# A fused transformer block on one core: a new order of the attention items on three engines, and three edits at the first and last items of a layer

## Chip, core and metric

The kernel runs on one core of a Trainium2 chip. The metric is the device time of one execution in microseconds (us). Engines: PE is TensorE, DVE is VectorE, ACT is ScalarE, POOL is GpSimd, SP is SyncE, which only issues DMAs here. Each engine runs its own list of instructions in order, and they meet by semaphores.

## What is computed

Two sequences of 1024 tokens with 256 features go through a cross attention, a ternary feed forward, a second cross attention, and then six "local" layers, which run from about 435 us to the end. One local layer is:

```python
for i in range(DEPTH):                       # 6
    x = attn_layer(shift_tokens(x), Wqkv[i], q_scale[i], k_scale[i], Wo[i]) + x
    x = ffn_layer(shift_tokens(x), ln_g[i], ln_b[i], W1[i], b1[i], W2[i], b2[i]) + x

def attn_layer(x, Wqkv, qs, ksc, Wo):        # 16 heads of 64
    q, k, v = split(x @ Wqkv)
    q, k = l2norm(q) * qs, l2norm(k) * ksc
    q = q * cos * scale + rotate_half(q) * sin * scale
    k = k * cos / scale + rotate_half(k) * sin / scale
    ...                                      # each window of 64 sees itself and the one before
    return softmax(8 * q @ k.T + mask) @ v @ Wo
```

## The kernel before

**Items.** A local layer's attention works in items: one tile of 128 tokens of one of the two sequences. A layer has 8 tiles, so 16 items, numbered here 0 to 15; `item.seq` alternates. After them comes the feed forward, tile by tile. On each engine a function `step(previous, item, following, second)` is written out by hand: it does the scores, softmax and values of `item`, the projections, rotation and norms of `following`, the transposed input of `second` (two items on) and the output product of `previous`. In item 0 there is no previous, in item 14 no second, in item 15 no following. Nothing but this written order and the semaphores sets the order of work.

**An item on PE.** Query projection of the next item (`query_or_key(0, following)`, 12 matmuls into `pairs[0]`), `turn_k(item)` (8 transposes of the item's own finished keys, `rot1`, L1905), half of the next values, the transposed input, the scores of both halves (8 heads each, into `pairs[1]` and `pairs[2]`), key projection of the next item (into `pairs[0]` again), `turn(1, probs[:, 0])` (half 0 of the probabilities transposed), the other half of the values, `values(item, 0)` (L1962), `turn(2, probs[:, 1])`, half of the output product of the previous item, `values(item, 1)`, `turn_q(following)` (from `rot0`), the rest of the output product, and `turn(1, values_sum)`, the transposed output of this item.

**The softmax.** `lower_scores` on DVE takes the maximum (`top`, L1461) and subtracts it (`probs`, L1464), for each half. `exponentials` (L1719) on ACT is the exp, PE transposes, `copy_probsT` (L1724) on ACT brings the transposed half from PSUM to SBUF, and `values` on PE waits for that copy.

**Norm and rotation of the next item's queries (0) and keys (1).** `square(i)` on ACT (L1670, from `pairs[0]` to `work`), `times_sin(i)` (L1424, L1426) and `times_cos(i)` (L1435) on DVE from `pairs[0]`, `sum_squares(i)` on DVE (a sum, L1450, and a small maximum, L1453), `seed_norms(i)` on ACT (L1679, L1681), and on POOL, in `rotate_tile`: `add_rotated` (`rot<-rot,sin_part`, L1308), `refine_norms` (four small operations, L1297 to L1303) and `scale_by_norms` (`rot<-rot,inverse`, L1315), which releases `turn_k` or `turn_q` by `normed[i]`. POOL's order for a sequence is add 0, refine 0, scale 0, refine 1, add 1, scale 1. `times_sin` waits for `squared[i]`, so DVE reads the product only when ACT has read it; `turn_q` waits for `cos_done[1]`, as it overwrites that product. For item 0's keys DVE does the addition (`add_first_keys`, L1441).

**The end of an item.** `values_out` on DVE (L1474 to L1482) divides by the sums; PE transposes the result, ACT copies it (`oT_hi`, L1815), DVE takes the rest (`split_oT`, L1496), and the output product of the next item's step waits for that.

**The last item.** Meanwhile the first tile of the feed forward is made ready: ACT copies the weights (`w1_hi`), POOL makes their rests in three pieces (L1369), PE transposes the normalised rows, and `split_xnT` on DVE (L1584) makes their rest, on which `hidden_chunk(0)` on PE waits.

Of the kernel before, what the change touches and what calls it, by code (L numbers as in the profile page):

```python
# [30 lines left out]
SEQS = 2  # L31
# [903 lines left out]
def local_layers(nc, stream, ident, early, attn_w, ffn_w, rope_tables, depth, kept, out):  # L935
# [12 lines left out]
    with counters, ctx:  # L948
# [325 lines left out]
        def _(pool):  # L1274
# [59 lines left out]
            def run_layer(layer, final):  # L1334
                layer_tiles = (layer * TILES + 1)
                def rotate_tile(t, before, adds_first_keys=True):
# [3 lines left out]
                    for seq in range(SEQS):  # L1340
                        add_rotated(0, seq, this)
                        pool.wait_ge(seeded[0][seq], this)
                        refine_norms(0, seq, norms_before)
                        scale_by_norms(0, seq, this, norms)
                        pool.wait_ge(seeded[1][seq], this)
                        refine_norms(1, seq, norms_before)
                        if seq or adds_first_keys:
                            add_rotated(1, seq, this)
                        scale_by_norms(1, seq, this, norms)

                rotate_tile(0, layer_tiles, adds_first_keys=False)
                for t in range(1, TILES):
                    rotate_tile(t, layer_tiles + t)

# [5 lines left out]
                def start(before, this):  # L1360
# [5 lines left out]
                    for f in FORDER[::2]:  # L1366
                        lo, raw, hi = [part.rearrange("p (c s n) -> p c s n", c=KC, s=2)[:, :, :, f * FS:min(FF, f * FS + 2 * FS)]
                                       for part in (w1_lo_cols[:, :], fw[:, 0:W1_COLS], w1_hi_cols[:, :].bitcast(F32))]
                        pool.tensor_tensor(lo, raw, hi, ALU.subtract).then_inc(w1_lo_done, 1)  # L1369

# [36 lines left out]
        def _(dve):  # L1407
# [30 lines left out]
            def add_first_keys(item):  # L1438
# [80 lines left out]
            def run_layer(layer, final):  # L1519
# [28 lines left out]
                def start(first, second):  # L1548
                    times_cos(1, first, None, pairs[2])
                    add_first_keys(first)  # L1550

                def step(previous, item, following, second):
# [7 lines left out]
                    lower_scores(item, 0, last)  # L1560
                    if following:
# [3 lines left out]
                    if not following:  # L1565
                        split_xnT(layer_tiles + 1, first_xnT)
                    lower_scores(item, 1, last)
                    if following:
                        times_sin(1, following, item)
                        sum_squares(1, following)  # L1570
                        times_cos(1, following, item)
# [77 lines left out]
        def _(act):  # L1649
# [104 lines left out]
            def run_layer(layer, final):  # L1754
# [22 lines left out]
                def step(previous, item, following, second):  # L1777
# [18 lines left out]
                    if following:  # L1796
                        keep_past(item)
                    if following:
                        seed_norms(0, following)
                        square(1, following, item)  # L1800
                    copy_probsT(item, 0, last)
                    exponentials(item, 1)
# [72 lines left out]
        def _(pe):  # L1875
# [112 lines left out]
            def run_layer(layer, final):  # L1988
# [34 lines left out]
                def step(previous, item, following, second):  # L2023
# [36 lines left out]
                    if previous:  # L2060
# [5 lines left out]
                        output(previous, 0, 2)  # L2066
                    pe.wait_ge(probsT_copied[1][seq], this)
                    values(item, 1).then_inc(o_ready[1][seq], 1)
                    if following:
                        pe.wait_ge(cos_done[1][following.seq], following.this)  # L2070
                        turn_q(following)
                    if previous:
# [265 lines left out]
```

## Time and profile before

| | |
|---|---|
| median of 3 runs | 3170.23 us (3169.7 to 3172.63) |
| the profiled execution | 3171.47 us, span 3169.7 us |
| PE busy | 2992.1 us, 94% |
| DVE, ACT, POOL busy | 2204.6, 1726.9, 1309.4 us (70%, 54%, 41%) |
| mean granted clock of PE | 0.988 of the full 2.4 GHz |
| third local layer: attention items, feed forward | about 1357 to 1697 us, then to about 1800 us |

The span runs from the first to the last instruction of the profiled execution; its own time is 1.8 us more. All times of the trace are us from the span's start. Busy shares are means over all stages.

### The profile page before, as it was taken

How to read it: one execution, taken by the hardware profiler on the slowest of the kernel's cores; microseconds unless marked ns; L12 is line 12 of the kernel's file. 1: busy time of each engine (PE TensorE's matmuls, PEld its weight loads, DVE VectorE, ACT ScalarE, POOL GpSimd, SP SyncE). 2: the span in 40 equal slices, each digit the busy share in tenths (PEclk: the TensorE clock that was granted, in tenths of full speed). 3: DMA queues.
4: the chain of work that ended last, by engine and by line, in shares of the span. 5: the costliest groups of instructions: out<-in, count | busy, mean ns of one | idle time of the engine just before them, and what ended most of it. 6: DMA issues, size and time to landing. Idle time of an engine off the chain costs nothing.

```text
span 3169.7 us, 76747 instructions
## 1 busy us (share of the span) xinstructions
PE 2992.1 (94%) x31034; PEld 2616.3 (83%) x31034; DVE 2204.6 (70%) x3496; ACT 1726.9 (54%) x2719; POOL 1309.4 (41%) x1665
## 2 busy tenths in 40 slices
PE   7867969999999999999999999999999999999999
PEld 6646858888988888988888988879888889888889
DVE  6685757776577776677775677775677765777765
ACT  4565545555555555555555555555555555555554
POOL 1022344544344544254443344453345443445440
PEclk9998989999999999999999999999999999999999
DMA  3100010001110002110002200012100011100011
GB/s 136 41 1 6 17 52 21 20 19 53 56 49 20 19 22 61 46 50 20 19 20 75 61 21 20 19 41 61 55 21 19 20 53 55 49 20 19 22 35 51
DMA packets 84410, 115.80 MB, mean 37 GB/s; under 512 B 12876, under 2 KB 70746, under 8 KB 80730
## 3 DMA queue, kind: packets, MB, share of 16 engines
q1 hardware_dynamic: 71130, 67.98, 7.1%
q10 hardware_dynamic: 12928, 42.91, 5.3%
q8 instruction: 247, 4.05, 0.5%
q14 instruction: 105, 0.86, 0.1%
HBM read 55.93 MB, written 4.19 MB: 19 GB/s over the span
## 4 chain that ended last, share of the span: by engine, by line
PE 56%; DVE 16%; issue 6%; ACT 4%; POOL 3%; SPq 1%; DMA 1%; DVEq 0%; ACTq 0%; POOLq 0%
PE pair L1905 11%; DVE top L1461 7%; PE pair L2010 4%; PE pair L2012 4%; PE pair L2011 4%; DVE probs L1464 3%; DVE sums L1450 3%; PE pair L1962 3%; ACT probs L1719 3%; PE pair L1889 3%; PE pair L1891 3%; PE pair L1890 3%; PE pair L1946 3%; PE small L1911 3%; PE small L1913 3%
## 5 line engine op out<-in xcount | busy, mean ns | idle before, releaser
L1308 POOL TENSOR_TENSOR rot<-rot,sin_part 128x1024 f32<-128x1024 f32 x186 | 443.3, 2383 | 445.1 <-DVE rot L1435 445.1
L1719 ACT ACTIVATE probs<-probs 128x1024 f32<-128x1024 f32 x192 | 203.3, 1059 | 320.2 <-DVE probs L1464 320.2
L1315 POOL TENSOR_TENSOR rot<-rot,inverse 128x1024 f32<-128x1024 f32 x192 | 365.9, 1906 | 21.3 <-POOL rot L1308 0.4
L2010 PE MATMUL pair<-x_hi,w_hi 128*114 128x256 f32 (+1 forms) x1152 | 330.4, 287 | 4.7 <-DVE x_lo L1584 4.7
L2012 PE MATMUL pair<-x_hi,w_lo 128*114 128x256 f32 (+1 forms) x1152 | 324.9, 282 | 0.0
L2011 PE MATMUL pair<-x_lo,w_hi 128*114 128x256 f32 (+1 forms) x1152 | 323.9, 281 | 0.0
L1889 PE MATMUL pair<-wqkv_hi,x_hi 128*128 128x512 f32 x720 | 300.2, 417 | 2.4 <-DVE x_lo L1491 2.4
L1891 PE MATMUL pair<-wqkv_hi,x_lo 128*128 128x512 f32 x720 | 283.5, 394 | 0.0
L1890 PE MATMUL pair<-wqkv_lo,x_hi 128*128 128x512 f32 x720 | 281.6, 391 | 0.0
L1670 ACT ACTIVATE work<-pair 128x1024 f32<-128x1024 f32 x186 | 189.3, 1018 | 166.2 <-PE pair L1891 165.9
L1461 DVE TENSOR_REDUCE top<-pair 128x8 f32<-128x1024 f32 x192 | 234.1, 1219 | 54.6 <-PE pair L1947 54.6
L1724 ACT ACTIVATE probsT<-pair 128x1024 f32<-128x1024 f32 x192 | 196.6, 1024 | 123.5 <-PE pair L1905 123.5
L1297 POOL TENSOR_TENSOR newton<-inverse 128x16 f32<-128x16 f32 x192 | 47.5, 247 | 516.6 <-ACT inverse L1681 516.6
L1962 PEld LDWEIGHTS pair<-V,probsT 128*64 128x64 f32 x3072 | 193.7, 138 | 73.5 <-issue 52.9
L1962 PE MATMUL pair<-V,probsT 128*64 128x65 f32 x3072 | 217.9, 224 | 23.4 <-ACT probsT L1724 23.4
L1464 DVE TENSOR_TENSOR probs<-pair,top 128x1024 f32<-128x1024 f32 x192 | 235.1, 1224 | 6.6
L1435 DVE TENSOR_TENSOR rot<-pair,layer_tables 128x1024 f32<-128x1024 f32 x192 | 233.4, 1216 | 0.0
L1911 PE MATMUL small<-wo_hi,oT_hi 128*128 128x256 f32 x768 | 229.7, 299 | 0.0
L1424 DVE TENSOR_TENSOR sin_part<-pair,layer_tables 128x512 f32<-128x512 f32 x192 | 131.7, 686 | 139.7 <-ACT work L1670 139.7
L1850 ACT ACTIVATE work<-pair,fw 114x256 f32<-114x256 f32 (+1 forms) x288 | 133.0, 470 | 173.1 <-PE pair L2012 173.1
L1905 PE MATMUL pair<-ident,probs 128*128 128x128 f32 x1536 | 204.5, 276 | 23.7 <-ACT probs L1719 14.3
L1450 DVE TENSOR_REDUCE sums<-work 128x16 f32<-128x1024 f32 x186 | 224.8, 1208 | 0.0
(264 smaller groups left out, 9079.6 us busy)
## 6 DMA issues: line engine op xcount, KB each, us to landing
V<-V ACTq DMA_DIRECT2D x96, 260.0 KB, 2.9
probs<-in_attn_w SPq DMA_DIRECT2D x30, 512.0 KB, 3.5
fw<-in_ffn_w ACTq DMA_DIRECT2D x6, 2140.0 KB, 9.2
xs<-stream SPq DMA_DIRECT2D x192, 64.0 KB
xs<-stream SPq DMA_DIRECT2D x192, 63.5 KB
attn_rest<-in_attn_w SPq DMA_DIRECT2D x6, 1152.0 KB, 5.3
layer_tables<-in_rope SPq DMA_DIRECT2D x6, 1024.0 KB, 5.8
bit_raw<-in_bit_w SPq DMA_DIRECT2D x3, 1024.0 KB, 6.9
```

The lines of the kernel that those rows point to most:

```text
L1308: pool.tensor_tensor(rot[i][:], rot[i][:], sin_part[i][:], ALU.add).then_inc(rotated[i][seq], 1)
L1315: pool.tensor_tensor(rot[i][:], rot[i][:], inv.to_broadcast([P, HEADS, HD]), ALU.mult)\
L1461: dve.tensor_reduce(top[:, cols], scores, AXIS_X, ALU.max).then_inc(top_ready[half][seq], 1)
L1464: dve.tensor_tensor(probs[:, half], scores, top[:, cols].rearrange("p (h o) -> p h o", o=1) .to_broadcast([P, HALF, P]), ALU.subtract).the ...
L1889: mm(out, hi[:, c, :], w_hi[:, c, :], start=(c == 0), stop=False)
L1890: mm(out, hi[:, c, :], w_lo[:, c, :], start=False, stop=False)
L1891: final = mm(out, lo[:, c, :], w_hi[:, c, :], start=False, stop=(c == KC - 1))
L1905: final = tr(pairs[g][:, c // 4, (c % 4) * P:(c % 4 + 1) * P], rows[:, c * P:(c + 1) * P], ident[:])
L1962: mm(out[0:WINDOW, :], probsT[half][:, at, 0:WINDOW], V[seq][1 - b][:, head, :], start=True, stop=True)
L2010: mm(out, w1_hi[:, c, at:at + n], x_hi[:, c, :, :], start=(c == 0), stop=False)
L2011: mm(out, w1_hi[:, c, at:at + n], x_lo[:, c, :, :], start=False, stop=False)
L2012: last = mm(out, w1_lo[:, c, at:at + n], x_hi[:, c, :, :], start=False, stop=(c == KC - 1))
```

## The change

Five things change. On ACT, `copy_probsT(item, 0)` and `exponentials(item, 1)` come ahead of `seed_norms(0)` and `square(1)` of the next item. On DVE, both halves are lowered ahead of `sum_squares(0)` and `split_xT`, and `times_cos(1)` comes ahead of `sum_squares(1)`. For item 15's keys, DVE does the addition of the rotated parts in item 14 (`add_keys`, the former `add_first_keys`), and POOL leaves it out. On PE, in item 0 alone, `turn_q(following)` comes ahead of `values(item, 1)`. On POOL, a wait for `split_xnT` stands behind each piece of the weights' rests.

```diff
--- before.py
+++ after.py
@@ -1333,7 +1333,7 @@
 
             def run_layer(layer, final):
                 layer_tiles = (layer * TILES + 1)
-                def rotate_tile(t, before, adds_first_keys=True):
+                def rotate_tile(t, before, vector_adds=None):
                     this = (before + 1)
                     norms_before = (before * NORM_OPS)
                     norms = (this * NORM_OPS)
@@ -1344,13 +1344,15 @@
                         scale_by_norms(0, seq, this, norms)
                         pool.wait_ge(seeded[1][seq], this)
                         refine_norms(1, seq, norms_before)
-                        if seq or adds_first_keys:
+                        if seq != vector_adds:
                             add_rotated(1, seq, this)
                         scale_by_norms(1, seq, this, norms)
 
-                rotate_tile(0, layer_tiles, adds_first_keys=False)
-                for t in range(1, TILES):
+
+                rotate_tile(0, layer_tiles, vector_adds=0)
+                for t in range(1, TILES - 1):
                     rotate_tile(t, layer_tiles + t)
+                rotate_tile(TILES - 1, layer_tiles + TILES - 1, vector_adds=SEQS - 1)
 
                 def inverse_stds(before, this):
                     for seq in range(SEQS):
@@ -1367,6 +1369,8 @@
                         lo, raw, hi = [part.rearrange("p (c s n) -> p c s n", c=KC, s=2)[:, :, :, f * FS:min(FF, f * FS + 2 * FS)]
                                        for part in (w1_lo_cols[:, :], fw[:, 0:W1_COLS], w1_hi_cols[:, :].bitcast(F32))]
                         pool.tensor_tensor(lo, raw, hi, ALU.subtract).then_inc(w1_lo_done, 1)
+
+                        pool.wait_ge(xnT_split, this)
 
                     inverse_stds(this, second)
                     lead = 4 * DIM
@@ -1435,7 +1439,7 @@
                 dve.tensor_tensor(rot[i][:], product, cos.to_broadcast([P, HEADS, HD]), ALU.mult)\
                     .then_inc(cos_done[i][item.seq], 1)
 
-            def add_first_keys(item):
+            def add_keys(item):
 
                 dve.wait_ge(cos_done[1][item.seq], item.this)
                 dve.tensor_tensor(rot[1][:], rot[1][:], sin_part[1][:], ALU.add).then_inc(rotated[1][item.seq], 1)
@@ -1547,7 +1551,7 @@
 
                 def start(first, second):
                     times_cos(1, first, None, pairs[2])
-                    add_first_keys(first)
+                    add_keys(first)
 
                 def step(previous, item, following, second):
                     last = item.before if item.seq == 0 else item.this
@@ -1558,17 +1562,19 @@
                         times_sin(0, following, item)
                         times_cos(0, following, item)
                     lower_scores(item, 0, last)
+                    if not following:
+                        split_xnT(layer_tiles + 1, first_xnT)
+                    lower_scores(item, 1, last)
                     if following:
                         sum_squares(0, following)
                     if second:
                         split_xT(second)
-                    if not following:
-                        split_xnT(layer_tiles + 1, first_xnT)
-                    lower_scores(item, 1, last)
                     if following:
                         times_sin(1, following, item)
+                        times_cos(1, following, item)
                         sum_squares(1, following)
-                        times_cos(1, following, item)
+                    if following and not second:
+                        add_keys(following)
                     if not following:
                         second_tile = (layer_tiles + 1)
                         statistics(second_tile, (layer_tiles + 2))
@@ -1795,11 +1801,11 @@
                     exponentials(item, 0)
                     if following:
                         keep_past(item)
+                    copy_probsT(item, 0, last)
+                    exponentials(item, 1)
                     if following:
                         seed_norms(0, following)
                         square(1, following, item)
-                    copy_probsT(item, 0, last)
-                    exponentials(item, 1)
                     copy_probsT(item, 1, last)
                     if not following:
                         keep_past(item)
@@ -2064,12 +2070,14 @@
                             pe.wait_ge(attn_added[seq], item.before)
                         pe.wait_ge(wo_lo_done, layer + 1)
                         output(previous, 0, 2)
+                    if not previous:
+                        pe.wait_ge(cos_done[1][following.seq], following.this)
+                        turn_q(following)
                     pe.wait_ge(probsT_copied[1][seq], this)
                     values(item, 1).then_inc(o_ready[1][seq], 1)
-                    if following:
+                    if previous:
                         pe.wait_ge(cos_done[1][following.seq], following.this)
                         turn_q(following)
-                    if previous:
                         output(previous, 1, 2)
                     pe.wait_ge(o_normed[seq], this)
                     turn(1, values_sum.rearrange("p h d -> p (h d)"), oT_ready[seq])
```

The rows below are the lists of instructions in program order, with the buffers' numbers; the line numbers in the changed file are 4 or 6 higher. First ACT, in an item of the middle (item 1 of the first local layer), from `exponentials` of half 0 on: `probs` are the scores on their way to probabilities, `work` the squares. Before:

```order
L1719 ACTIVATE probs<-probs 128x1024
L1714 ACTIVATE kT1<-kT1 128x8x64
L1679 ACTIVATE inverse0<-sums0 128x16
L1681 ACTIVATE inverse0<-inverse0 128x16
L1670 ACTIVATE work<-pair0 128x1024
L1724 ACTIVATE probsT<-pair1 128x1024
L1719 ACTIVATE probs<-probs 128x1024
L1724 ACTIVATE probsT<-pair2 128x1024
```

With the change:

```order
L1725 ACTIVATE probs<-probs 128x1024
L1720 ACTIVATE kT1<-kT1 128x8x64
L1730 ACTIVATE probsT<-pair1 128x1024
L1725 ACTIVATE probs<-probs 128x1024
L1685 ACTIVATE inverse0<-sums0 128x16
L1687 ACTIVATE inverse0<-inverse0 128x16
L1676 ACTIVATE work<-pair0 128x1024
L1730 ACTIVATE probsT<-pair2 128x1024
```

The copy from `pair1` and the second exp moved ahead of the two seed operations and the square. Next DVE in the same item, from the first `lower_scores` to the norms of the next item's keys. Before:

```order
L1461 TENSOR_REDUCE top<-pair1 128x8
L1464 TENSOR_TENSOR probs<-pair1,top 128x1024
L1450 TENSOR_REDUCE sums0<-work 128x16
L1453 TENSOR_TENSOR sums0<-sums0,smallest 128x16
L1491 TENSOR_TENSOR x_lo<-small1,x_hi 128x2x128
L1461 TENSOR_REDUCE top<-pair2 128x8
L1464 TENSOR_TENSOR probs<-pair2,top 128x1024
L1424 TENSOR_TENSOR sin_part1<-pair0,layer_tables 128x16x32
L1426 TENSOR_TENSOR sin_part1<-pair0,layer_tables 128x16x32
L1450 TENSOR_REDUCE sums0<-work 128x16
L1453 TENSOR_TENSOR sums0<-sums0,smallest 128x16
L1435 TENSOR_TENSOR rot1<-pair0,layer_tables 128x1024
```

With the change:

```order
L1465 TENSOR_REDUCE top<-pair1 128x8
L1468 TENSOR_TENSOR probs<-pair1,top 128x1024
L1465 TENSOR_REDUCE top<-pair2 128x8
L1468 TENSOR_TENSOR probs<-pair2,top 128x1024
L1454 TENSOR_REDUCE sums0<-work 128x16
L1457 TENSOR_TENSOR sums0<-sums0,smallest 128x16
L1495 TENSOR_TENSOR x_lo<-small1,x_hi 128x2x128
L1428 TENSOR_TENSOR sin_part1<-pair0,layer_tables 128x16x32
L1430 TENSOR_TENSOR sin_part1<-pair0,layer_tables 128x16x32
L1439 TENSOR_TENSOR rot1<-pair0,layer_tables 128x1024
L1454 TENSOR_REDUCE sums0<-work 128x16
L1457 TENSOR_TENSOR sums0<-sums0,smallest 128x16
```

The rows of `pair2` moved ahead of the sums of the queries' squares and of `x_lo`, and `rot1`, the cosine product of the keys, moved ahead of the sums of their squares. Last, DVE in item 14 from `times_sin` of item 15's keys to the first row of `values_out`. Before:

```order
L1424 TENSOR_TENSOR sin_part1<-pair0,layer_tables 128x16x32
L1426 TENSOR_TENSOR sin_part1<-pair0,layer_tables 128x16x32
L1450 TENSOR_REDUCE sums1<-work 128x16
L1453 TENSOR_TENSOR sums1<-sums1,smallest 128x16
L1435 TENSOR_TENSOR rot1<-pair0,layer_tables 128x1024
L1474 RECIPROCAL rden<-pair1 128x14
L1475 RECIPROCAL rden<-pair2 128x2
```

With the change:

```order
L1428 TENSOR_TENSOR sin_part1<-pair0,layer_tables 128x16x32
L1430 TENSOR_TENSOR sin_part1<-pair0,layer_tables 128x16x32
L1439 TENSOR_TENSOR rot1<-pair0,layer_tables 128x1024
L1454 TENSOR_REDUCE sums1<-work 128x16
L1457 TENSOR_TENSOR sums1<-sums1,smallest 128x16
L1445 TENSOR_TENSOR rot1<-rot1,sin_part1 128x1024
L1478 RECIPROCAL rden<-pair1 128x14
L1479 RECIPROCAL rden<-pair2 128x2
```

Here too the cosine product moved up, and the addition `rot1<-rot1,sin_part1` is new between the sums and `values_out`; it is gone from POOL's list at that place.

## Rows read from the trace of the kernel before

**Rows 1.** The page's clock slices.
```profile
PEclk9998989999999999999999999999999999999999
```

**Rows 2.** Waits of PE: line, releaser, total, times, longest.
```profile
PE pair L1962 <- ACT probsT L1724: 23.4, 90, 1.1
PE pair L1905 <- POOL rot L1315: 17.3, 12, 1.8
```

**Rows 3.** Timeline of PE, one item: start, duration, line, tiles.
```profile
1419.30 0.28 PE L1905 MATMUL pair<-ident,rot 128*128 128x128 f32 x1
...
1427.03 1.03 PE L1905 MATMUL pair<-ident,probs 128*128 128x128 f32 x8
...
1440.41 0.27 PE L1905 MATMUL pair<-ident,rot 128*128 128x128 f32 x1
```

**Rows 4.** Timeline of ACT, same item.
```profile
1425.75 1.06 ACT L1719 ACTIVATE probs<-probs 128x1024 f32<-128x1024 f32 x1 [3.14 <-DVE probs L1464]
1426.72 0.61 ACT L1714 ACTIVATE kT<-kT 128x512 f32<-128x512 f32 x1
1427.24 0.20 ACT L1679 ACTIVATE inverse<-sums 128x16 f32<-128x16 f32 x1
...
1427.59 1.01 ACT L1670 ACTIVATE work<-pair 128x1024 f32<-128x1024 f32 x1
1428.50 1.02 ACT L1724 ACTIVATE probsT<-pair 128x1024 f32<-128x1024 f32 x1
...
1433.45 0.22 ACT L1679 ACTIVATE inverse<-sums 128x16 f32<-128x16 f32 x1
```

**Rows 5.** Timeline of DVE, same item.
```profile
1428.55 1.22 DVE L1464 TENSOR_TENSOR probs<-pair,top 128x1024 f32<-128x1024 f32 x1
1429.70 0.68 DVE L1424 TENSOR_TENSOR sin_part<-pair,layer_tables 128x512 f32<-128x512 f32 x1
...
1430.89 1.21 DVE L1450 TENSOR_REDUCE sums<-work 128x16 f32<-128x1024 f32 x1
1432.13 0.17 DVE L1453 TENSOR_TENSOR sums<-sums,smallest 128x16 f32<-128x16 f32 x1
...
1434.62 0.25 DVE L1474 RECIPROCAL rden<-pair 128x14 f32<-128x14 f32 x1 [1.18 <-PE pair L1964]
...
1435.94 0.28 DVE L1482 TENSOR_TENSOR attn_rest<-pair,rden 128x128 f32<-128x128 f32 x1
```

**Rows 6.** Timeline of POOL, same item.
```profile
1433.99 0.22 POOL L1297 TENSOR_TENSOR newton<-inverse 128x16 f32<-128x16 f32 x1 [3.13 <-ACT inverse L1681]
...
1435.07 2.40 POOL L1308 TENSOR_TENSOR rot<-rot,sin_part 128x1024 f32<-128x1024 f32 x1
1437.61 1.91 POOL L1315 TENSOR_TENSOR rot<-rot,inverse 128x1024 f32<-128x1024 f32 x1
```

**Rows 7.** Timeline of PE, first and last items of this layer.
```profile
1356.59 0.30 PE L1905 MATMUL pair<-ident,rot 128*128 128x128 f32 x1 [1.11 <-POOL rot L1315]
...
1377.06 0.27 PE L1905 MATMUL pair<-ident,rot 128*128 128x128 f32 x1
...
1651.61 0.27 PE L1905 MATMUL pair<-ident,rot 128*128 128x128 f32 x1
1672.07 0.30 PE L1905 MATMUL pair<-ident,rot 128*128 128x128 f32 x1 [1.84 <-POOL rot L1315]
1681.44 0.37 PE L2010 MATMUL pair<-x_hi,w_hi 128*114 128x256 f32 x1 [0.49 <-DVE x_lo L1584]
1684.92 0.33 PE L1905 MATMUL pair<-ident,probs 128*128 128x128 f32 x1 [0.73 <-ACT probs L1719]
```

**Rows 8.** Timeline of POOL, last item of this layer.
```profile
1670.02 1.90 POOL L1315 TENSOR_TENSOR rot<-rot,inverse 128x1024 f32<-128x1024 f32 x1
```

**Rows 9.** Groups of DVE by line and form.
```profile
L1584 DVE TENSOR_TENSOR x_lo<-work,x_hi 128x512 fp32r<-128x512 f32 x6 | 14.8, 2466 | 2.2 <-ACT x_hi L1835 2.2
...
L1441 DVE TENSOR_TENSOR rot<-rot,sin_part 128x1024 f32<-128x1024 f32 x6 | 12.3, 2044 | 0.2
```

## The prediction

> **What bounds the kernel now.** I read the busy shares, then who PE waits for, then one item of a middle layer as a timeline on each engine. PE is busy 94% of the span, so the question is only whether its waits get shorter or longer. The list of waits has two large entries inside the local layers [rows 2]: `values` waits for ACT's copy of the transposed probabilities, 23.4 us in 90 waits, 0.26 us each, about once per item; and `turn_k` or its like waits for POOL's `scale_by_norms`, 17.3 us in 12 waits, two per layer. So in the middle items PE waits for ACT a little, and for POOL never. An item there lasts 21.11 us, from one `turn_k` to the next [rows 3].
>
> That POOL is never waited for in the middle doesn't say that it has time. The second row of `scale_by_norms` of this item's turn starts at 1437.61 and lasts 1.91, so it ends at 1439.52, and `turn_k` starts at 1440.41 [rows 3, 6]. Where PE does wait for that row, it starts 0.15 us after POOL's end (POOL 1670.02 + 1.90 = 1671.92, PE at 1672.07) [rows 7, 8]. So the keys' norms have a slack of 1440.41 - 1439.52 - 0.15 = 0.74 us per item. This slack is what the change has to live on.
>
> **The middle items (1 to 13), ACT and DVE reordered.** What it removes: the copy of half 0 moves ahead of the seeds and the square. Now it runs at 1428.50, and the transposes that it waits for end at 1427.03 + 1.03 = 1428.06 [rows 3, 4], so it comes 0.4 us earlier, and the wait of 0.26 us in front of `values` goes. Both halves are lowered together, so half 1 is lowered before its exp can start, and the exp is no longer held up by DVE. Worth at most 23.4 us and what follows the second exp.
>
> What it adds: `square(1)` now stands behind the second exp. `times_sin(1)` waits for that square, `times_cos(1)` comes behind it, and the sum of the keys' squares behind both. From there ACT seeds and POOL refines, adds and scales. I walk this chain in us after the start of `turn_k` (K), with the distances of the rows:
>
> - `turn(1, probs 0)` starts at K + 7.73 (1427.03 - 1419.30) and ends at 8.76 [rows 3]; ACT's copy at 8.8.
> - The copy lasts 1.02, and ACT starts its next operation 0.09 before the end of one (1425.75 + 1.06 against 1426.72): second exp at 9.7, seeds of the queries at 10.7 (0.97 on). From seed to square 0.35 (1427.24 to 1427.59): square at 11.05, done at 12.05 [rows 4].
> - `times_sin(1)` at 12.1; next operation 1.19 later (1429.70 to 1430.89): `times_cos(1)` at 13.3; as long as the 1.22 us row, so the sum 1.15 later (1428.55 to 1429.70), at 14.4; the maximum 1.24 later, at 15.65, and done at 15.8 [rows 5].
> - ACT's seeds at 15.85; POOL 0.54 after the seeds' start (1433.45 to 1433.99), at 16.4; its addition 1.08 later, at 17.5; the scaling 2.54 later, at 20.0; that lasts 1.91, and PE starts 0.15 later: 22.1 [rows 4, 6, 8].
>
> So the next `turn_k` can't start before K + 22.1, and before the change it started at K + 21.11. The chain starts and ends at `turn_k` and everything in it waits for the step before it, so it repeats: an item lasts 22.1, whatever PE saves elsewhere. Before, the seeds ran at K + 14.15; now at 15.85, 1.7 later, of which 0.74 is slack. +0.97 us per item (22.08 - 21.11). With it `values_out` on DVE starts only behind the sum, at 15.8, and ends 1.6 later (1434.62 to 1435.94 + 0.28) [rows 5], at 17.4, where PE could have come for it at about 16.9: a wait of 0.5 us that falls inside the item and costs nothing more, as the chain of norms is longer. From item 1's `turn_k` to item 14's are 13 such distances per layer: 12.6 us.
>
> **Item 0.** `turn_k` stands at 1356.59 and item 1's at 1377.06, 20.47 us [rows 7]. The same chain runs here, for item 1's keys: 22.1, +1.6 us. The transposes of the queries ahead of `values(item, 1)` on PE need `cos_done[1]` (14.5), so they move a wait and hold up `values` by 1 us; but DVE's `values_out` is behind its sum until 15.8 anyway, and the norms decide at 22.1. I take 0 for this edit; if the chain of norms weren't there it would cost up to 1 us, 6 in all.
>
> **Item 14 with `add_keys` on DVE.** The addition takes 2.04 us there [rows 9] against POOL's 2.40 [rows 6], and takes POOL's part off the chain to item 15's `turn_k`, which waits 1.84 us for POOL now [rows 7]. But it is written ahead of `values_out`. From the end of the maximum (15.8, and some 0.5 later here, as the scores of this item take the full masks): addition to 18.3, `values_out` to 19.9, transposes 1.0, ACT's copy 1.0, `split_oT` 1.2 (by the rows of the same size): 23.1. Item 15 can't start its first output product before that; now it starts right after `turn_k`, 1672.07 - 1651.61 = 20.46 plus 0.8, 21.3 [rows 7]. So +1.8, and with hand-offs I take +2.0; the bounds are 0 (if the addition fell into DVE's idle time) and 3.
>
> **Item 15 with the wait on POOL.** `split_xnT` takes 2.47 us there [rows 9], while a DVE operation of 512 columns takes 0.68 [rows 5]; POOL's pieces run at the same time. With POOL held back it should take about 0.7. PE waits 0.49 for it and 0.73 for the second exp, which stands behind it [rows 7]: -1.2 us. POOL's later pieces are not wanted for some us. Bounds -1.5 and 0.
>
> **Sum.** 12.6 + 1.6 + 2.0 - 1.2 = 15.0 us per layer, 6 layers: 90 us. The profiled execution took 3171.5 us (span 3169.7), so 3261.5; it stands 1.2 over the median of the runs, which I set against: **3260 us**.
>
> **The rivals.**
>
> 1. *The norms' chain, as above* (80%): 3260 us. For it: every step is an engine's own order and a duration that hardly varies. Against: nine hand-offs, each good to 0.05 us or so; an error of 0.2 us per item is 16 us. Own range 3230 to 3290.
> 2. *PE stays the bound* (6%), the side of the gain: the chain fits into the item and the wait of `values` is gone. This needs a chain under 21.1, a whole us less than walked; it could be if the square or the sums started on another signal than I read. Then 23.4 and 7 us (6 x 1.2) go: 3140 us.
> 3. *The two cancel* (4%): the chain is 21.1 and the ends balance: 3170 us. A difference of 0.2%, 6 us, is about what a measurement of this kernel can tell from none.
> 4. *The clock falls* (7%). PE now gets two waits per item, 1.0 and 0.5 us. The granted clock stood at nine tenths of full speed or more in every slice of the local layers but the one in which they start [rows 1], although items 0 and 15 have waits of over 1 us. If waits in every item brought spells of the lower level, 1 us lost per item is 96 us more: 3350 us.
> 5. *POOL and DVE block each other in the middle items* (3%). `split_xnT`, two inputs from SBUF, shows that one can hold the other up by nearly 2 us. The small maximum of the sums has two such inputs too. It comes at K + 15.65; POOL's scaling of the queries ends at 10.7 + 0.54 + 1.2 + 1.9 = 14.3. If it came 1.4 us earlier, or POOL later, DVE would wait up to 1.9 us in each of 78 items: 148 us more, 3400 us. The Trainium skill ("SBUF — State Buffer", Who interferes with whom) says that a DVE instruction with two SBUF inputs and a GpSimd one that reads SBUF exclude each other for the whole instruction, the later one waiting. The 2.47 us against 0.68 agree with it [rows 5, 9]. By that rule the addition on DVE in item 14 also holds POOL's refining until its end, which moves item 15's `turn_k` but not the `split_oT` behind which the output product waits, so the sum by it is the same.
>
> **How the numbers follow.** Cases 1, 4 and 5 are slower, 90%; case 2 faster, 6%; case 3 the same, 4%. The range must leave out at most 2 in 10: case 1 with the bounds of the two ends (item 14 0 to 3 instead of 2.0, item 15 0 to -1.5: -14 to +13 us) and 0.25 us per middle item (20 us) either way gives 3225 to 3295.
>
> **What would show it.** In the profile after: PE waits for POOL's L1315 about once per item, near 1.0 us, 80 to 100 us in all, where it was 17.3; the wait of `values` for the copy nearly gone; a wait of about 0.5 us per item for DVE's `values_out`; `turn_k` every 22.1 us; `split_xnT` at 0.7 us; in item 15 a wait for `split_oT` ahead of the output product. I am wrong if PE doesn't wait for POOL in the middle items, or if the seeds of the keys run earlier than K + 15.8.

## The result, and the profile after

| | before | changed |
|---|---|---|
| median | 3171.43 us (3169.7 to 3172.9, 4 runs) | 3265.31 us (3261.46 to 3268.63, 4 runs) |
| ratio to before, 95% interval | | 1.0296 [1.0283, 1.0309] |
| span of the profiled execution | 3169.7 us | 3266.8 us |

The change makes the kernel 3% slower: 94 us in the medians, 97 in the profiled executions, against the 90 forecast. The profiled one is the longest of its four runs. Engines and clock on the page after:

```profile
PE 3028.1 (93%) x31026; PEld 2622.2 (80%) x31034; DVE 2193.1 (67%) x3502; ACT 1735.3 (53%) x2719; POOL 1294.0 (40%) x1659
...
PEclk9998979999999999999999999999999999999999
```

PE does the same work, and the clock's slices have one `7` now, at about 410 to 490 us, where the kernel before had an `8` [rows 1]: that is the beginning of the first local layer. The list of PE's waits inside the local layers is another one (line, releaser, total, times, longest):

```profile
PE pair L1911 <- POOL rot L1315: 66.7, 90, 1.2
PE pair L1911 <- DVE attn_rest L1486: 36.3, 96, 1.8
...
PE pair L1911 <- DVE rot L1439: 13.7, 6, 2.3
...
PE small L1917 <- DVE oT_lo L1500: 5.2, 6, 0.9
```

Against [rows 2]: the wait of `values` for ACT's copy, 23.4 us, has left the list. POOL, waited for twice a layer before, is waited for in 90 places, 66.7 us, by `turn_k` of nearly every item (0.74 us each in the middle). DVE's `values_out` (`attn_rest`) costs 36.3 us in 96 places, once per item: 1.76 us in each item 0, 0.21 in the mean of the middle items. New are six waits of up to 2.3 us for `rot` of DVE, one per layer, and six for `split_oT`.

**A middle item.** Timeline of PE from one `turn_k` to the next, item 2 to item 3 of the third layer:

```profile
1437.58 0.33 PE L1911 MATMUL pair<-ident,rot 128*128 128x128 f32 x1 [0.73 <-POOL rot L1315]
...
1445.38 1.03 PE L1911 MATMUL pair<-ident,probs 128*128 128x128 f32 x8
...
1459.62 0.33 PE L1911 MATMUL pair<-ident,rot 128*128 128x128 f32 x1 [0.73 <-POOL rot L1315]
```

22.04 us, where it was 21.11 [rows 3]. The times below are from this item's `turn_k`, K = 1437.58. The same item on ACT:

```profile
1446.45 1.03 ACT L1730 ACTIVATE probsT<-pair 128x1024 f32<-128x1024 f32 x1 [0.77 <-PE pair L1911]
1447.37 1.05 ACT L1725 ACTIVATE probs<-probs 128x1024 f32<-128x1024 f32 x1
1448.32 0.21 ACT L1685 ACTIVATE inverse<-sums 128x16 f32<-128x16 f32 x1
...
1448.68 1.01 ACT L1676 ACTIVATE work<-pair 128x1024 f32<-128x1024 f32 x1
...
1453.51 0.22 ACT L1685 ACTIVATE inverse<-sums 128x16 f32<-128x16 f32 x1 [2.05 <-DVE sums L1457]
```

The reader should see that the first three follow each other without a gap: copy at K + 8.87, second exp at 9.79, seeds at 10.74, square at 11.10; and that the keys' seeds come at 15.93, where they came at 14.15 [rows 4]. On DVE:

```profile
1449.72 0.69 DVE L1428 TENSOR_TENSOR sin_part<-pair,layer_tables 128x512 f32<-128x512 f32 x1 [1.59 <-ACT work L1676]
...
1450.92 1.22 DVE L1439 TENSOR_TENSOR rot<-pair,layer_tables 128x1024 f32<-128x1024 f32 x1
1452.06 1.21 DVE L1454 TENSOR_REDUCE sums<-work 128x16 f32<-128x1024 f32 x1
1453.30 0.18 DVE L1457 TENSOR_TENSOR sums<-sums,smallest 128x16 f32<-128x16 f32 x1
...
1454.70 0.28 DVE L1486 TENSOR_TENSOR attn_rest<-pair,rden 128x128 f32<-128x128 f32 x1
```

`times_sin` right behind the square at 12.14, cosine 13.34, sum 14.48, maximum 15.72; `values_out` ends at 17.40. On POOL:

```profile
1454.05 0.22 POOL L1297 TENSOR_TENSOR newton<-inverse 128x16 f32<-128x16 f32 x1 [2.10 <-ACT inverse L1687]
...
1455.13 2.39 POOL L1308 TENSOR_TENSOR rot<-rot,sin_part 128x1024 f32<-128x1024 f32 x1
1457.66 1.90 POOL L1315 TENSOR_TENSOR rot<-rot,inverse 128x1024 f32<-128x1024 f32 x1
```

Refining at 16.47, addition 17.55, scaling 20.08 and done at 21.98, and PE's transposes 0.06 later, at 22.04.

**Item 0.** Timeline of PE, third layer: `turn_k` of item 0, `turn_q`, the start of `values(item, 1)`, the output's transposes, `turn_k` of item 1:

```profile
1392.08 0.30 PE L1911 MATMUL pair<-ident,rot 128*128 128x128 f32 x1 [1.05 <-POOL rot L1315]
...
1406.69 0.33 PE L1911 MATMUL pair<-ident,rot 128*128 128x128 f32 x1 [2.29 <-DVE rot L1439]
...
1408.14 0.37 PE L1968 MATMUL pair<-V,probsT 128*64 128x65 f32 x1
...
1411.91 0.33 PE L1911 MATMUL pair<-ident,attn_rest 128*128 128x128 f32 x1 [1.76 <-DVE attn_rest L1486]
...
1415.60 0.28 PE L1911 MATMUL pair<-ident,rot 128*128 128x128 f32 x1
```

From the first to the last 23.52 us, 20.47 before [rows 7]. PE waits 2.29 us ahead of `turn_q`, and then the first matmul of `values` lasts 0.37 us and the others 0.32, where they last 0.27 and 0.22 in item 0 of the last layer. The stretches of item 0 that hold this wait, one per layer (engine busy times with their counts, then the granted clock of TensorE):

```profile
core 0: us, PE busy (x) PEld busy (x) DVE busy (x) ACT busy (x) POOL busy (x), PEclk, DMA share, GB/s
457.00:466.00 9.00, 5.14 (x76) 4.32 (x70) 5.15 (x10) 4.40 (x9) 5.62 (x10) 0.76 0.00 0
931.00:941.00 10.00, 6.45 (x83) 5.29 (x81) 5.69 (x11) 5.42 (x10) 5.71 (x10) 0.83 0.01 2
1403.00:1412.00 9.00, 4.95 (x63) 4.12 (x59) 5.28 (x9) 4.00 (x8) 5.98 (x10) 0.81 0.01 2
1874.00:1884.00 10.00, 5.94 (x60) 5.26 (x57) 5.28 (x9) 3.72 (x6) 7.18 (x11) 0.71 0.00 0
2345.00:2355.00 10.00, 5.95 (x68) 5.12 (x63) 5.28 (x9) 3.99 (x8) 6.89 (x11) 0.71 0.01 2
2818.00:2828.00 10.00, 5.95 (x84) 5.12 (x81) 5.28 (x9) 5.25 (x10) 6.61 (x11) 1.00 0.01 2
```

The clock is granted at a mean of 0.71 to 0.83 in five of the six layers, that is, a part of each stretch at 1.2 GHz instead of 2.4, and at 1.00 in the last. From `turn_k` to `turn_k`, item 0 takes 26.07, 23.82, 23.52, 24.53, 26.08 and 22.25 us in the six layers: long where the clock fell, 22.25 where it didn't. Counted from item 0's `turn_k`, `values(item, 1)` starts at 16.06 us in the third layer and 15.63 in the last; before it was 13.87. In the middle of the layer it stays up (items 1 to 14 of the third layer, same columns):

```profile
1417.00:1734.00 317.00, 300.28 (x3416) 253.12 (x3415) 226.56 (x306) 168.44 (x246) 148.22 (x174) 1.00 0.09 23
```

**Items 14 and 15.** The form of `split_xnT` whose rows were in [rows 9] (shortest, median and longest in ns), and the addition for item 15's keys on DVE with POOL's first two refining steps at that time:

```profile
L1590 DVE TENSOR_TENSOR x_lo<-work,x_hi x6: 691/692/693, 788.1 to 3144.8; 128x512 fp32r<-128x512 f32 x6
```

```profile
1718.53 1.22 DVE L1445 TENSOR_TENSOR rot<-rot,sin_part 128x1024 f32<-128x1024 f32 x1
```

```profile
1719.19 0.63 POOL L1297 TENSOR_TENSOR newton<-inverse 128x16 f32<-128x16 f32 x1 [2.09 <-ACT inverse L1687]
1719.90 0.22 POOL L1299 TENSOR_TENSOR newton<-newton,sums 128x16 f32<-128x16 f32 x1
```

`split_xnT` went from 2466 to 692 ns. The addition takes 1.22 us here, and POOL's first refining step, 0.22 us otherwise, stretches to the end of it.

**Where the 97 us of the span are**, from the starts of the `turn_k` rows, sums over the six layers:

| part | before | changed | difference |
|---|---|---|---|
| middle: item 1 to item 14, 78 distances | 1647.7 | 1719.8 | +72.1 |
| item 0 to item 1 | 122.9 | 146.3 | +23.4 |
| item 14 to item 15 | 122.7 | 124.0 | +1.3 |
| item 15 and feed forward, to the next layer's first `turn_q` | 813.3 | 812.2 | -1.1 |
| all else | | | +1.4 |

### The profile page after: what moved, and what is told of

Read it like the earlier page. It is cut to its first block, busy times and chain, and to the rows that moved or that the text cites. A ratio compares the mean times of both kernels' runs of the same rounds, so it can differ in the third digit from the quotient of the medians.

```text
span 3266.8 us, 76739 instructions
## 1 busy us (share of the span) xinstructions
PE 3028.1 (93%) x31026; PEld 2622.2 (80%) x31034; DVE 2193.1 (67%) x3502; ACT 1735.3 (53%) x2719; POOL 1294.0 (40%) x1659
## 4 chain that ended last, share of the span: by engine, by line
PE 44%; POOL 14%; DVE 11%; ACT 8%; issue 7%; DMA 1%; SPq 1%; DVEq 0%; ACTq 0%; POOLq 0%
PE pair L1911 7%; POOL rot L1308 6%; POOL rot L1315 5%; PE pair L1952 5%; PE pair L2016 4%; PE pair L2018 4%; PE pair L2017 4%; PE pair L1895 3%; DVE rot L1439 3%; DVE sums L1454 3%; ACT work L1676 3%; ACT probs L1725 3%; PE pair L1897 3%; PE pair L1896 3%; DVE sin_part L1430 2%
## 5 line engine op out<-in xcount | busy, mean ns | idle before, releaser
L1308 POOL TENSOR_TENSOR rot<-rot,sin_part 128x1024 f32<-128x1024 f32 x180 | 427.1, 2373 | 322.4 <-DVE rot L1439 322.4
L1911 PE MATMUL pair<-ident,rot 128*128 128x128 f32 x1536 | 210.6, 281 | 80.4 <-POOL rot L1315 66.7
L1911 PEld LDWEIGHTS pair<-ident,rot 128*128 128x128 f32 x1536 | 166.5, 141 | 125.7 <-POOL rot L1315 90.2
L1500 DVE TENSOR_TENSOR oT_lo<-pair,oT_hi 128x1024 fp32r<-128x1024 f32 x96 | 117.6, 1225 | 188.5 <-ACT oT_hi L1821 188.5
```

Of the source, the lines that this page charges most:

```text
L1308: pool.tensor_tensor(rot[i][:], rot[i][:], sin_part[i][:], ALU.add).then_inc(rotated[i][seq], 1)
L1911: final = tr(pairs[g][:, c // 4, (c % 4) * P:(c % 4 + 1) * P], rows[:, c * P:(c + 1) * P], ident[:])
```

## The experiments

Times are medians; ratios are to the kernel before, measured beside it, with the 95% interval. "Item" is the mean distance of `turn_k` in the middle.

| kernel | median us | ratio | item us | item 0 us |
|---|---|---|---|---|
| changed | 3265.31 | 1.0296 [1.0283, 1.0309] | 22.05 | 22.25 to 26.08 |
| changed, early `turn_q` undone | 3252.78 | 1.0256 [1.0242, 1.027] | 22.05 | 22.00 to 22.03 |
| before + both orders only | 3269.49 | 1.0307 [1.0293, 1.0321] | 22.04 | 22.01 to 22.74 |
| before + the three end edits only | 3180.63 | 1.0029 [1.0018, 1.0041] | 21.12 | 21.86 |
| changed, square ahead of seeds | 3242.84 | 1.0222 [1.0208, 1.0236] | 21.69 | 23.00 to 26.54 |
| before + ACT's order only | 3313.35 | 1.0447 [1.0432, 1.0461] | 22.68 | 21.90 to 23.54 |
| before + POOL's wait only | 3160.86 | 0.9965 [0.9951, 0.9978] | 21.13 | 20.47 |
| before + early `turn_q` only | 3183.08 | 1.0034 [1.0021, 1.0047] | 21.13 | 21.86 to 23.49 |
| before + two lighter moves | 3143.46 | 0.991 [0.9896, 0.9923] | 20.79 | 20.14 |
| the same + POOL's wait and the addition on DVE | 3142.42 | 0.9907 [0.9893, 0.992] | 20.78 | 20.14 |
| the same + POOL's wait only | 3137.02 | 0.9891 [0.9876, 0.9907] | 20.79 | 20.14 |

### The early turn_q undone

```diff
-                    if not previous:
-                        pe.wait_ge(cos_done[1][following.seq], following.this)
-                        turn_q(following)
                     pe.wait_ge(probsT_copied[1][seq], this)
                     values(item, 1).then_inc(o_ready[1][seq], 1)
-                    if previous:
+                    if following:
                         pe.wait_ge(cos_done[1][following.seq], following.this)
                         turn_q(following)
+                    if previous:
                         output(previous, 1, 2)
```

> The changed kernel, with the query transposes of item 0 back behind values(item, 1) on PE. Theory (the early turn_q makes one long wait of 2.29 us, the granted clock falls after it in five of six layers, and item 0 takes 23.5 to 26.1 us from turn_k to turn_k): item 0 goes to 22.1 us in all layers, its clock stays at the full level, 14 us less than the changed kernel, about 3252 us. Rival (the clock falls because of all the waits that the reorder brings, not of this one): item 0 stays uneven and the time near 3265 us.

Measured 3252.78 us, and the clock in item 0's stretch (third layer, columns as above):

```profile
1395.00:1407.00 12.00, 8.37 (x97) 6.85 (x94) 6.62 (x11) 6.38 (x11) 7.93 (x11) 1.00 0.11 24
```

Item 0 is 22.00 to 22.03 us in every layer, as the chain of norms has it. So the early `turn_q` makes the long wait, with the wait gone the clock holds in this execution, and the middle's own waits don't bring it down. It costs 12.5 us in the changed kernel. Between the two profiled executions item 0 gives 14.2 us of the difference. With the clock up the edit costs only 22.25 - 22.01 = 0.24 us per layer, 1.4 us; the rest is PE's work at the lower level.

### Both orders alone, and the ends alone

The first is the kernel before with the diff's parts in ACT's and DVE's `step` but for `add_keys`; the second is the changed kernel with those parts put back:

```diff
                     lower_scores(item, 0, last)
-                    if not following:
-                        split_xnT(layer_tiles + 1, first_xnT)
-                    lower_scores(item, 1, last)
                     if following:
                         sum_squares(0, following)
                     if second:
                         split_xT(second)
+                    if not following:
+                        split_xnT(layer_tiles + 1, first_xnT)
+                    lower_scores(item, 1, last)
                     if following:
                         times_sin(1, following, item)
-                        times_cos(1, following, item)
                         sum_squares(1, following)
+                        times_cos(1, following, item)
...
                     exponentials(item, 0)
                     if following:
                         keep_past(item)
-                    copy_probsT(item, 0, last)
-                    exponentials(item, 1)
                     if following:
                         seed_norms(0, following)
                         square(1, following, item)
+                    copy_probsT(item, 0, last)
+                    exponentials(item, 1)
                     copy_probsT(item, 1, last)
```

> The kernel before, with the new orders of ACT and DVE in the items and none of the three edits at the first and last items. Theory (the chain of the keys' norms makes every middle item 22.05 us instead of 21.12): +72 us for 78 middle distances, +10 for item 0 (22.1 us), +12 for item 15's turn_k, which waits for POOL's addition again: about 3266 us. Rival (the reorder by itself is harmless and the other edits bring the loss): about 3171 us.

> The changed kernel with both orders of ACT and DVE put back, so only the three edits at the ends are left. Theory: POOL's wait gives back 7 us, the addition on DVE falls into DVE's idle time and gives 2, the early turn_q costs 7 or more (a wait of 1.5 us in item 0): 3169 us if the clock holds, up to 3180 if it falls there. Rival (the three edits all help): about 3155 us.

The orders alone give 3269.49 us: they are enough for all the loss. Their item 0 has the waits of the run above (1.11 and 1.74 us), and yet it took 22.7 instead of 22.0 us in two of six layers, with the clock at 0.66 in a stretch of 5 us. So the clock can fall behind shorter waits than 2.29 us too, and what it does behind the same waits differs from layer to layer. Their wait for POOL reaches 3.5 us, at item 15's `turn_k`, where POOL has the addition back:

```profile
PE pair L1905 <- POOL rot L1315: 87.3, 94, 3.5
```

There the clock fell in all six layers (a mean of 0.76 to 0.88 in stretches of 14 us around that `turn_k`). Beside the new orders the two edits for the last items do pay: this run is 16.7 us over the one above, which has them and otherwise the same orders.

The ends alone give 3180.63 us, at the upper end of what was expected though the clock held in item 0 (21.86 us in all six layers). Waits of PE there:

```profile
PE small L1917 <- DVE oT_lo L1500: 9.0, 6, 1.5
PE pair L1911 <- DVE rot L1439: 8.9, 6, 1.5
PE pair L2025 <- DVE xn L1549: 6.6, 6, 1.1
```

The early `turn_q` makes PE wait 1.5 us per layer (`rot`), and item 0 takes 1.4 us more, as expected. But the two edits for the last items, expected to give 9 us together, gave almost nothing: from item 14's `turn_k` to the next layer's first `turn_q` (in the last layer, to the end) is 935.4 us in six layers, 936.0 before. In two of the layers the clock fell in item 15 (a mean of 0.83 in 10 us), and they took 1.8 us more than the other layers. Between layers in which it held in both kernels, the two edits give 0.4 to 0.8 us. Item 15's `turn_k` comes 2.0 us earlier (18.44 instead of 20.45), and PE then waits 1.5 us for `split_oT` and 1.1 us for the normalised rows.

### One place in ACT's queue

```diff
                     if following:
-                        seed_norms(0, following)
                         square(1, following, item)
+                        seed_norms(0, following)
                     copy_probsT(item, 1, last)
```

> The changed kernel, with square(1) ahead of seed_norms(0) on ACT, one place in one queue. It takes 0.35 us out of the chain of the keys' norms and puts 1.0 us into that of the queries. Theory (the keys' chain sets the item): middle items 21.7 instead of 22.05 us, 27 us less, about 3238 us. Rival (values_out on DVE or the queries' norms set it): no gain, 3265 us or more.

Measured 3242.84 us, and two `turn_k` of the middle, with the end of the keys' chain on POOL between them:

```profile
1447.54 1.09 PE L1911 MATMUL pair<-ident,rot 128*128 128x128 f32 x8
...
1469.22 1.09 PE L1911 MATMUL pair<-ident,rot 128*128 128x128 f32 x8
```

```profile
1467.26 1.91 POOL L1315 TENSOR_TENSOR rot<-rot,inverse 128x1024 f32<-128x1024 f32 x1
```

21.68 us apart, 0.36 less than in the changed kernel, for 0.35 us less in the chain, and `turn_k` starts 0.05 us behind POOL's end. This is the clearest sign that the chain is what sets the item. The queries' norms are later, and PE waits 0.62 us for them at `turn_q`; that costs nothing, as `turn_k` still waits for the keys' norms. Item 0 grew a little: its `turn_q` waits 3.10 us for the queries' norms, the clock fell in four of six layers, and the item takes 24.6 us in the mean (24.4 in the changed kernel). In the medians 22.5 us came back instead of 27; between the two profiled executions it is 31, of which the middle has 28.0. The profiled one is the fastest of this kernel's four runs, and in which layers the clock fell in the others isn't shown.

### ACT's order alone

> The kernel before, with the new order of ACT alone. DVE still lowers half 1 behind the queries' sums and sums the keys' squares ahead of times_cos(1). Theory: square(1) starts at K + 11.8 behind the second exp (DVE lowers half 1 later), times_cos(1) ends at 16.6 behind the sum, and turn_q must wait for it, which moves values_out to 18.2 and the end of the item: 22.65 us per middle item, +1.5 x 78, +12 for item 0, about 3300 us, with a possible fall of the clock on top. So the move of times_cos(1) on DVE would be a repair of what ACT's new order does. Rival (only the chain through the keys' norms counts): 21.75 us per item, about 3225 us.

Measured 3313.35 us (this kernel has ACT's part of the diff and nothing else). `turn_q` in two middle items:

```profile
1438.95 1.09 PE L1905 MATMUL pair<-ident,rot 128*128 128x128 f32 x8 [1.47 <-DVE rot L1435]
...
1461.62 1.09 PE L1905 MATMUL pair<-ident,rot 128*128 128x128 f32 x8 [1.47 <-DVE rot L1435]
```

22.67 us apart, each behind a wait of 1.47 us for the cosine product, where the changed kernel has none in the middle. So the new order of DVE is a repair of ACT's. The trace shows the shares of its two parts: without the earlier lowering of half 1 the second exp starts at K + 10.53 instead of 9.79, 0.74 us later, and with it the square; the rest of the delay of `times_cos(1)`, 15.42 instead of 13.34, is its place behind the sum. Ahead of the sum it lengthens the keys' chain by 1.15 us and shortens the way to `turn_q`. The time is 13 us over the expectation: the middle items took 1.55 us more each where the sum had 1.5 (4 us), item 14 takes 1.0 us longer too (6 us), and the median is 3 us over the profiled execution. Item 0 came out as expected, 12 us in all, the 1.6 us by which the clock made it longer in two layers included. In the middle, with this wait of 1.47 us in each of 78 items, the clock never fell (third layer, columns as above):

```profile
1423.00:1716.00 293.00, 268.93 (x3085) 231.13 (x3084) 203.35 (x273) 150.67 (x221) 133.90 (x156) 1.00 0.08 19
```

### POOL's wait alone, and the early turn_q alone

```diff
                         pool.tensor_tensor(lo, raw, hi, ALU.subtract).then_inc(w1_lo_done, 1)
 
+                        pool.wait_ge(xnT_split, this)
```

> The kernel before with POOL's wait for split_xnT as its only change. Theory: split_xnT takes 0.7 instead of 2.47 us, PE loses its waits of 0.49 and 0.73 us in item 15, 7 us in all: 3164 us. Rival (the gain is given back by POOL's later pieces of the weights' rests or by the second tile's norms): within 2 us of before.

> The kernel before with the early turn_q in item 0 as its only change. Theory: PE waits 1.5 us for times_cos(1) there with values(item, 1) behind it, item 0 goes from 20.47 to 21.86 us, +8 us, 3180 us, with the clock at the full level. Rival (with the old order of the items it lets PE use its wait for the second copy): 3165 us.

POOL's wait gives 10 us, 1.7 per layer, somewhat more than expected. The early `turn_q` costs 11 us in the kernel before as well: it isn't only bad beside the new orders. Item 0 is 21.86 to 21.88 us in five layers, and 23.49 in the last, where the granted clock of the stretch is 0.89.

### A lighter reorder

The chain names what may move and what may not: `square(1)` must stay early, and the copy and the second exp can gain without it.

```diff
                     if following:
-                        seed_norms(0, following)
                         square(1, following, item)
                     copy_probsT(item, 0, last)
+                    if following:
+                        seed_norms(0, following)
                     exponentials(item, 1)
...
                     if following:
                         sum_squares(0, following)
-                    if second:
-                        split_xT(second)
                     if not following:
                         split_xnT(layer_tiles + 1, first_xnT)
                     lower_scores(item, 1, last)
+                    if second:
+                        split_xT(second)
```

> The kernel before, with two smaller moves: on ACT seed_norms(0) goes behind copy_probsT(item, 0) but square(1) stays ahead of it, and on DVE split_xT goes behind the lowering of half 1. Theory: the copy ends 0.4 us earlier, so values(item, 0) no longer waits, the second exp ends at K + 11.23 instead of 11.57, the keys' square is not held up, and its chain keeps its slack: a middle item 20.78 instead of 21.12 us, 27 us less, about 3145 us. Rival (PE's time is its own, or the norms' slack of 0.74 us is used up all the same): 3165 us or more.

Measured 3143.46 us, 0.9% under before. ACT's timeline in a middle item, from the square on:

```profile
1417.61 1.02 ACT L1670 ACTIVATE work<-pair 128x1024 f32<-128x1024 f32 x1
1418.53 1.02 ACT L1724 ACTIVATE probsT<-pair 128x1024 f32<-128x1024 f32 x1
1419.43 0.22 ACT L1679 ACTIVATE inverse<-sums 128x16 f32<-128x16 f32 x1
...
1419.86 1.06 ACT L1719 ACTIVATE probs<-probs 128x1024 f32<-128x1024 f32 x1
```

and the `turn_k` around it:

```profile
1409.67 0.28 PE L1906 MATMUL pair<-ident,rot 128*128 128x128 f32 x1
...
1430.48 0.28 PE L1906 MATMUL pair<-ident,rot 128*128 128x128 f32 x1
```

The square is 7.94 us behind `turn_k` (8.29 before), the copy 8.86 (9.20), the second exp 10.19 (10.51), and the item takes 20.79 us in the mean. Here PE's own work is the bound: it waits nowhere in such an item for more than 0.1 us, and POOL is done with the keys' norms 0.9 us before `turn_k`.

> The same two smaller moves, together with POOL's wait for split_xnT and DVE's addition for item 15's keys, with turn_q in its old place. Theory: the two edits at the last item came to 0.1 us per layer in the run with the ends alone, so about 3144 us. Rival (they help as they were priced in the prediction, 1.2 us per layer for the wait): 3137 us.

> The kernel before with the two smaller moves and POOL's wait for split_xnT, without DVE's addition for item 15's keys. Theory (the addition, ahead of values_out and of the first statistics, is what kept the gain of the wait away in the last run: there PE waits 1.5 us for split_oT and 1.1 us for the normalised rows in each item 15): the gains add, 28 + 10 us, about 3133 us. Rival (the wait gives nothing once the items are shorter): 3142 us.

With both edits for the last items 3142.42 us, nothing beyond the lighter moves. With POOL's wait alone 3137.02 us, the fastest kernel here; its interval [0.9876, 0.9907] still touches that of the other two. The layers' ends tell them apart better: from item 14's `turn_k` to the next layer's first `turn_q`, 155.2 us in layers two to five with the wait alone, 156.8 with the addition too. The reason is in item 15. With the addition, DVE's `normalise` for the two sequences is:

```profile
1660.78 0.41 DVE L1549 TENSOR_SCALAR xn<-xs,moments,rstd 128x256 f32<-128x256 f32 x1 [0.39 <-POOL rstd L201]
1661.69 2.14 DVE L1549 TENSOR_SCALAR xn<-xs,moments,rstd 128x256 f32<-128x256 f32 x1 [0.50 <-POOL rstd L201]
```

and on POOL:

```profile
1661.57 2.11 POOL L1371 TENSOR_TENSOR w_lo<-fw,w_hi 128x912 fp32r<-128x912 f32 x1
```

The second takes 2.14 us instead of 0.41, and starts just behind POOL's first piece of the weights' rests. Counted from item 14's `turn_k`, that piece starts at 23.8 us with the addition and 25.1 without, and the second normalising at 23.9 and 23.5: the addition made ACT's weight copy, and so POOL's piece, come earlier than the normalising that it used to follow.

## Why the prediction came out as it did

**What bounds the items: right.** The chain of the keys' norms was walked to 22.1 us, and 22.05 is the mean of 78. All its stations are where they were forecast, within 0.1 us; the last step, POOL to PE, took 0.06 instead of 0.15 us, so the slack was 0.83 us and not 0.74. +72 us came against 12.6 x 6 = 76. One place in ACT's queue moved the item by just its share of the chain, which no other account here explains. Two of the signs that I had named came out smaller: PE waits 0.74 us for POOL per item and not 1.0, 66.7 us in all and not 80 to 100, and 0.21 us for `values_out` and not 0.5. The wait for POOL is only what PE's own work leaves of the chain.

**The gain at `values`: right in kind.** The wait is gone and worth nothing, since PE's time isn't what sets the item once the chain is longer. Where the chain is left its slack, the same two gains are worth 28 us.

**Item 0: missed.** The step "I take 0 for this edit" failed, and with it the +1.6 us per layer: it is +3.9 (23.4 us against 9.6). The prediction let `values` be held up by 1 us, and let the norms decide the end all the same. It was held up by 1.8 (15.63 us behind `turn_k` against 13.87), so even with the clock up PE's way ends at 22.25 us, 0.2 behind the chain's 22.0. And the clock fell in five of six layers, at the wait of 2.29 us, which made PE's way longer by 1.3 to 3.8 us more. The rival of the falling clock was put in the wrong place: I had it in the middle, where waits of 0.7 us per item didn't bring it down. Its premise hid something too: the page's slices of about 80 us [rows 1] don't show short falls. Already in the kernel before, the clock fell in item 15 of two layers, as here in the second (columns as above):

```profile
1212.00:1232.00 20.00, 15.91 (x185) 13.75 (x183) 13.41 (x21) 11.85 (x14) 13.80 (x13) 0.91 0.35 106
```

**Item 14: the size was off.** +2.0 us was forecast; the way to item 15's `turn_k` grew by 0.2, the wait for `split_oT` behind it is 0.9, and the first output product comes 22.6 us behind item 14's `turn_k` instead of 21.3: +1.3. The addition takes 1.22 us, not 2.04: that row [rows 9] was the addition for item 0's keys, at another place, and had DVE held up by POOL in it. The Trainium skill ("SBUF — State Buffer", Who interferes with whom) says that such a pair of instructions excludes each other, the later one waiting. The trace agrees, with 1.22 us when POOL is idle and POOL's small step held until DVE's end.

**Item 15: nearly right.** The wait on POOL does what was said, 692 ns, and gives 1.7 us per layer by itself, not 1.2.

That the total came so close, 97 us of the span against 90, is in part luck: item 0 took 13.8 us more than forecast, the middle 3.5 less, items 14 and 15 with the feed forward 4.6 less together, and 1.4 us lie outside these. How much item 0 takes hangs on the layers in which the clock falls.

## What to carry to other kernels

Before moving work behind a copy that looks late, follow every consumer of what is delayed around the loop, back to the engine that is the bound: a slack of 0.8 us per item was all there was, and 1.8 were spent. If the loop's length can be added up from rows, one place in one queue tests it, and shows which operation may move instead. A wait that is harmless in the sum of a schedule can still cost more than itself if the clock falls at it. In item 0 a wait of 2.29 us had that in five layers of six and one of 1.5 us in one of twelve; in the middle 0.7 us, and even 1.47 us, in every item never had it.

## What the hardware showed that was not expected

The granted clock fell at a wait of 2.29 us in item 0 of five layers, and held in the sixth with the same program and the same wait. At a wait of 3.10 us (the square first) it fell in four of six. With waits of 1.5 us (the ends alone and the early `turn_q` alone) it held in item 0 of eleven of twelve layers, and with 1.11 and 1.74 us it held in all six in one kernel (the early `turn_q` undone) and fell in two of six in another (the orders alone). In the middle items a wait of 1.47 us in each of 78 never brought it down (ACT's order alone). So the length of one wait doesn't decide it. Item 0 has several waits close together, 1.76 us for `values_out` behind the one at `turn_q` among them, and the middle items have not; that this is the cause is not shown. `normalise`, one input from SBUF and a scalar per row, took 2.14 us instead of 0.41 where it started 0.12 us behind a subtraction on POOL.
